# GRU scan, attention and expert layer: a shorter first step and a reordered split of the scan weights

**Trace summary.** The page is one execution under the profiler, slowest core; times in us unless marked ns, Lnnn a source line. Parts: engine busy times, 40 slices in busy tenths (PEclk is TensorE's granted clock), DMA queues, the critical chain, the costliest instruction groups (busy, mean ns, idle before and its releaser), DMA issues.

```text
span 533.4 us, 11305 instructions
## 1 busy us (share of the span) xinstructions
PE 515.9 (97%) x3512; PEld 463.4 (87%) x3512; DVE 327.0 (61%) x954; ACT 190.4 (36%) x610; POOL 47.8 (9%) x79
## 2 busy tenths in 40 slices
PE   6999999999999999998899999987999999999996
PEld 4999999999999999998688988865888888888885
DVE  3455555555565655545577676389666666666665
ACT  4345555545455555544434434231111111111110
POOL 2100000000000000000001002034111111111110
PEclk9999999999999999999999999999899999999999
DMA  7741010101001010000000000001000000000000
GB/s 241 235 173 41 20 40 20 39 20 39 10 10 39 20 39 0 28 4 0 2 0 1 0 0 0 1 0 42 20 30 21 20 26 23 20 20 29 20 20 29
DMA packets 17953, 17.87 MB, mean 34 GB/s; under 512 B 2312, under 2 KB 17168, under 8 KB 17936
## 3 DMA queue, kind: packets, MB, share of 16 engines
q1 hardware_dynamic: 17936, 17.66, 10.0%
HBM read 13.33 MB, written 4.19 MB: 33 GB/s over the span
## 4 chain that ended last, share of the span: by engine, by line
PE 91%; DVE 2%; ACT 2%; POOL 2%; DMA 1%; issue 1%; SPq 0%; DVEq 0%; POOLq 0%; ACTq 0%
PE bank L1226 31%; PE bank L1038 31%; PE bank L1034 14%; PE bank L1101 5%; PE bank L1174 3%; PE bank L1164 1%; PE bank L1144 1%; POOL xl L421 1%; PE bank L1120 1%; DMA rows<-in_w 1%; PE bank L1155 1%; PE bank L1239 1%; PE bank L1156 1%; PE bank L1136 1%; PE bank L1128 0%
## 5 line engine op out<-in xcount | busy, mean ns | idle before, releaser
L1038 PE MATMUL bank<-hT,u 128*128 (+1 forms) x1024 | 121.8, 272 | 1.4 <-DVE hT L753 1.4
L1038 PEld LDWEIGHTS bank<-hT,u 128*128 128x128 f32 x1024 | 120.0, 192 | 1.9 <-DVE hT L753 1.8
L1226 PE MATMUL bank<-we_hi,xh 128*128 128x512 f32 x256 | 102.9, 402 | 4.3 <-POOL xl L421 4.0
L1226 PE MATMUL bank<-we_lo,xh 128*128 128x512 f32 x256 | 101.8, 398 | 0.0
L1226 PE MATMUL bank<-we_hi,xl 128*128 128x512 f32 x256 | 101.6, 397 | 0.0
L949 DVE SCALAR_TENSOR_TENSOR acc_b<-bank,coef,acc_b 128x256 f32<-128x256 f32 x120 | 56.8, 477 | 36.4 <-ACT acc_b L586 36.4
L1038 PE MATMUL bank<-rh,u 128*128 128x64 f32 x512 | 67.6, 275 | 0.0
L1226 PEld LDWEIGHTS bank<-we_hi,xh 128*128 128x128 f32 x256 | 48.4, 189 | 16.5 <-POOL xl L421 4.4
L1038 PEld LDWEIGHTS bank<-rh,u 128*128 128x128 f32 x512 | 62.3, 192 | 0.0
L1034 PE MATMUL bank<-seq_hi,w_hi 128*128 (+1 forms) x192 | 59.2, 308 | 2.2 <-ACT bank L474 2.2
L1226 PEld LDWEIGHTS bank<-we_hi,xl 128*128 128x128 f32 x256 | 48.5, 189 | 11.8
(11 more groups left out here) (143 smaller groups left out, 642.3 us busy)
## 6 DMA issues: line engine op xcount, KB each, us to landing
stage<-in_xT SPq DMA_DIRECT2D x16, 256.0 KB, 2.5
rows<-in_x SPq DMA_DIRECT2D x4, 1024.0 KB, 10.1
out<-acc_a SPq DMA_DIRECT2D x32, 128.0 KB, 1.7
we_stage<-in_weT SPq DMA_DIRECT2D x8, 256.0 KB, 3.0
rows<-in_c SPq DMA_DIRECT2D x1, 768.0 KB, 4.3
rows<-in_w SPq DMA_DIRECT2D x2, 384.0 KB, 6.4
u<-in_u SPq DMA_DIRECT2D x1, 768.0 KB, 8.3
wqvk<-in_wqvk SPq DMA_DIRECT2D x1, 192.0 KB, 3.1
```

Of the source, the lines that this page charges most:

```text
L1038: return pe.matmul(gate_steps(gate, parity, m)[:, sl], u[:, k, gate * D + m * P:gate * D + (m + 1) * P], rhs, start=False, stop=(k == KC - ...
L1226: last = pe.matmul(banks[pair_banks[p][q]][:], x[:, p, k, :], w[:, k, cols], start=(n == 0), stop=(n == KC * SPLITS - 1))
```

**Old kernel.**

- median of 3 runs: 535.11 us (535.03 to 537.41)
- profiled execution: 535.23 us, span 533.4 us, granted TensorE clock 0.997
- busy share of the span: PE 97%, PEld 87%, DVE 61%, ACT 36%, POOL 9%
- first matmul that reads `seq_hi`, first that reads `u`: 12.07 us, 16.46 us
- `u` issued, and time to landing: 4.21 us, 8.3 us

**Task.**

```python
vz, vr, vh = video @ C_z + b_z, video @ C_r + b_r, video @ C + b   # 64 x 256 each
def step(h, xs):                       # h0 = 0, 64 steps
    xzt, xrt, xht = xs                 # x_t @ W_z, x_t @ W_r, x_t @ W
    z = sigmoid(xzt + h @ U_z + vz)
    r = sigmoid(xrt + h @ U_r + vr)
    hh = tanh(xht + r * h @ U + vh)
    return (1 - z) * h + z * hh
x = x + attention(all h)
x = x + experts(softmax-weighted x)    # top 2 of 8
```

**Patch.** The high part of the weights is made for the update gate and candidate columns first (512 of 768 columns of each chunk), and for the reset gate's columns after them; the low parts likewise. VectorE makes `v_term` and two of the seeds ahead of its low parts; ScalarE makes the other seed between its two high parts. GpSimd makes the low part of the first input group. Step 0 has no products with `u` and none of the reset and keep work: its hidden state is `update * cand`. TensorE makes the reset gate's input products of group 0 after those of the other two gates. The seeds of parity 1 come after step 0. Steps 1 to 3 each issue 12 products of group 1 (FILL + SPLITS) in place of the 9 of steps 0 to 3. The first eight steps are written out ahead of the loop on TensorE. A line "..." marks what is left out.

```diff
+        s_seed_first = [sem("s_seed_first0"), sem("s_seed_first1")]
+        s_wr_hi = sem("s_wr_hi")
+        s_wr_split = sem("s_wr_split")
         s_h = sem("s_h")
...
             sp.wait_ge(s_wsplit, KC)
+            sp.wait_ge(s_wr_split, 1)
             sp.wait_ge(s_vterm, 1)
...
+            pool.wait_ge(s_first_hi, 1)
+            pool.tensor_tensor(seq_lo[:, :, 0:GS * B], stage[:, 0, :, 0:GS * B], seq_hi[:, :, 0:GS * B].bitcast(F32),
+                               ALU.subtract).then_inc(s_first_split, 1)
+
             pool.memset(be_parts[:].bitcast(F32), 0.0).then_inc(s_be_clear, 1)
...
+            Z_H = slice(Z_GATE * D, (H_GATE + 1) * D)
+            R_COLS = slice(R_GATE * D, (R_GATE + 1) * D)
             act.wait_ge(s_first, 16)
...
                 act.wait_ge(s_w[k], 16)
-                act.copy(w_hi[:, k], w_raw[:, k]).then_inc(s_whi, 1)
+                act.copy(w_hi[:, k, Z_H], w_raw[:, k, Z_H]).then_inc(s_whi, 1)
+                if k == 0:
+                    act.wait_ge(s_opened, 1)
+                    act.wait_ge(s_vterm, 1)
+                    act.copy(reset_cand_bank(0, 0),
+                             v_term[:, R_GATE::H_GATE, 0].unsqueeze(2).to_broadcast([P, 2, GS, B])).then_inc(s_seed_first[0], 1)
+            act.copy(w_hi[:, :, R_COLS], w_raw[:, :, R_COLS]).then_inc(s_wr_hi, 1)
+            act.wait_ge(s_stage[1], 16)
+            act.copy(group(1)[0], stage[:, 1]).then_inc(s_hi, 1)
+
+            def first_step():
+
+                for m in range(KC):
+                    act.wait_ge(s_cgate, m + 1)
+                    act.activation(cand[:, m, :], gate_steps(H_GATE, 0, m)[:, 0], ACT.Tanh).then_inc(s_cand, 1)
+                act.wait_ge(s_zgate, 1)
+                act.activation(update[:], update_bank(0)[:, 0], ACT.Sigmoid).then_inc(s_z, 1)
+
             def input_high(i, parity):
...
-            act.wait_ge(s_stage[1], 16)
-            act.copy(group(1)[0], stage[:, 1]).then_inc(s_hi, 1)
-            act.wait_ge(s_vterm, 1)
-            act.wait_ge(s_opened, 1)
-            seed(0)
+            first_step()
             seed(1)
             def scan_step(i, s):
+                if isinstance(i, int) and i == 0 and s == 0:
+                    return
                 t = i * (2 * GS) + s
...
-            def seed(parity):
+            def update_seed(parity):
...
-
-            dve.wait_ge(s_first_hi, 1)
-            dve.tensor_tensor(seq_lo[:, :, 0:GS * B], stage[:, 0, :, 0:GS * B], seq_hi[:, :, 0:GS * B].bitcast(F32),
-                              ALU.subtract).then_inc(s_first_split, 1)
-            def weights_low(k):
-
-                dve.wait_ge(s_whi, k + 1)
-                dve.tensor_tensor(w_lo[:, k], w_raw[:, k], w_hi[:, k].bitcast(F32), ALU.subtract).then_inc(s_wsplit, 1)
-
-            weights_low(0)
...
                               ALU.add).then_inc(s_vterm, 1)
-            weights_low(1)
+            dve.wait_ge(s_opened, 1)
+            dve.wait_ge(s_vterm, 1)
+            update_seed(0)
+            dve.tensor_copy(reset_cand_bank(0, 1),
+                            v_term[:, R_GATE::H_GATE, 1].unsqueeze(2).to_broadcast([P, 2, GS, B])).then_inc(s_seed_first[1], 1)
+            for k in range(KC):
+                cols = slice(Z_GATE * D, (H_GATE + 1) * D)
+                dve.wait_ge(s_whi, k + 1)
+                dve.tensor_tensor(w_lo[:, k, cols], w_raw[:, k, cols], w_hi[:, k, cols].bitcast(F32),
+                                  ALU.subtract).then_inc(s_wsplit, 1)
+            cols = slice(R_GATE * D, (R_GATE + 1) * D)
+            dve.wait_ge(s_wr_hi, 1)
+            dve.tensor_tensor(w_lo[:, :, cols], w_raw[:, :, cols], w_hi[:, :, cols].bitcast(F32),
+                              ALU.subtract).then_inc(s_wr_split, 1)
+            dve.wait_ge(s_hi, 1)
+            hi, lo = group(1)
+            dve.tensor_tensor(lo, stage[:, 1], hi.bitcast(F32), ALU.subtract).then_inc(s_split, 1)
+            dve.wait_ge(s_z, 1)
+            for k in range(KC):
+                dve.wait_ge(s_cand, KC + k + 1)
+                dve.tensor_tensor(hT[:, k, B:2 * B], update[:, k, :], cand[:, k, :], ALU.mult).then_inc(s_h, 1)
...
-            dve.wait_ge(s_vterm, 1)
-            dve.wait_ge(s_opened, 1)
-            seed(0)
-            seed(1)
-            dve.wait_ge(s_hi, 1)
-            hi, lo = group(1)
-            dve.tensor_tensor(lo, stage[:, 1], hi.bitcast(F32), ALU.subtract).then_inc(s_split, 1)
+            update_seed(1)
             def scan_step(i, s):
+                if isinstance(i, int) and i == 0 and s == 0:
+                    return
                 t = i * (2 * GS) + s
...
                 for k in range(KC):
-                    dve.wait_ge(s_r, t * KC + (k + 1))
+                    dve.wait_ge(s_r, t * KC + (k + 1) - KC)
                     dve.tensor_tensor(rh[:, k, :], reset[:, k, :], h_old[:, k, :], ALU.mult).then_inc(s_rh, 1)
-                dve.wait_ge(s_keep, t + 1)
+                dve.wait_ge(s_keep, t)
                 dve.tensor_tensor(kept[:], keep[:], h_old, ALU.mult)
...
                     dve.tensor_tensor(zc[:, k, :], update[:, k, :], cand[:, k, :], ALU.mult).then_inc(s_zc, 1)
-                    dve.wait_ge(s_zc, t * KC + (k + 1))
+                    dve.wait_ge(s_zc, t * KC + (k + 1) - KC)
                     dve.tensor_tensor(h_new[:, k, :], zc[:, k, :], kept[:, k, :], ALU.add).then_inc(s_h, 1)
...
                     if s % GS == GS - 1 and not last_round:
-                        seed(parity)
+                        update_seed(parity)
...
-            def scan_eight(i, last_round):
-                for s in range(2 * GS):
+            def scan_eight(i, last_round, first=0):
+                for s in range(first, 2 * GS):
                     t = i * (2 * GS) + s
...
                     last.then_inc(s_zgate, 1)
-                    if sl == 0:
+                    if sl == 0 or s == first:
                         pieces = iter(())
...
-                            pe.wait_ge(s_seed_rh, (i * 2 + (parity + 2)) * KC)
+                            pe.wait_ge(s_seed_rh, (i * 2 + (parity + 1)) * KC)
                             pe.wait_ge(s_seed_z, i * 2 + (parity + 2))
...
                             if m == 0:
-                                pe.wait_ge(s_rh, t * KC + (k + 1))
+                                pe.wait_ge(s_rh, t * KC + (k + 1) - KC)
                             last = gate_product(H_GATE, parity, sl, m, k, rh[:, k, :])
                         last.then_inc(s_cgate, 1)
-                    issue(pieces, FILL)
-
-            pe.wait_ge(s_first_split, 1)
+                    issue(pieces, FILL if first == 0 or parity == 1 else FILL + SPLITS)
+
+            def first_terms(gate, m, k, w, x):
+
+                cols = slice(gate * D + m * P, gate * D + (m + 1) * P)
+                return pe.matmul(gate_steps(gate, 0, m), w[:, k, cols],
+                                 x[:, k, 0:GS * B].rearrange("p (s b) -> p s b", s=GS),
+                                 start=False, stop=False, skip_group_check=True)
+
+            needed_first = ((Z_GATE, 0), (Z_GATE, 1), (H_GATE, 0), (H_GATE, 1))
+            pe.wait_ge(s_seed_z, 1)
             for k in range(KC):
-                pe.wait_ge(s_wsplit, k + 1)
-                pieces = input_terms(0, 0, (k,))
-
-                for m in range(KC):
-                    pe.wait_ge(s_seed_rh, m + 1)
-                    issue(pieces, 2 * SPLITS)
-                pe.wait_ge(s_seed_z, 1)
-                issue(pieces, KC * SPLITS)
+                pe.wait_ge(s_whi, k + 1)
+                for gate, m in needed_first:
+                    if k == 0 and gate == H_GATE:
+                        pe.wait_ge(s_seed_first[m], 1)
+                    first_terms(gate, m, k, w_hi, seq_hi)
+                if k == 0:
+                    pe.wait_ge(s_first_split, 1)
+                for gate, m in needed_first:
+                    first_terms(gate, m, k, w_hi, seq_lo)
+            pe.wait_ge(s_wsplit, KC)
+            for m in range(KC):
+                for k in range(KC):
+                    last = first_terms(H_GATE, m, k, w_lo, seq_hi)
+                last.then_inc(s_cgate, 1)
+            for m in range(KC):
+                for k in range(KC):
+                    last = first_terms(Z_GATE, m, k, w_lo, seq_hi)
+            last.then_inc(s_zgate, 1)
+            pe.wait_ge(s_wr_split, 1)
+            for m in range(KC):
+                pe.wait_ge(s_cand, KC + m + 1)
+                for k in range(KC):
+                    for w, x in ((w_hi, seq_hi), (w_hi, seq_lo), (w_lo, seq_hi)):
+                        last = first_terms(R_GATE, m, k, w, x)
+                last.then_inc(s_rgate, 1)
             pe.wait_ge(s_u, 16)
-            with pe.Fori(0, T // (2 * GS) - 1) as i:
+            scan_eight(0, False, first=1)
+            with pe.Fori(1, T // (2 * GS) - 1) as i:
                 scan_eight(i, False)
```

**After the run.** Change in run time: -1.7%.

The kernel after takes 526.00 us (median of 6 runs, 525.84 to 528.55); the kernel before took 535.11 us beside it (6 runs, 534.66 to 537.41). The ratio is 0.983, with a 95% interval of 0.981 to 0.986: 9.1 us faster. The forecast was 530.5 us, in a range of 529.4 to 532.2 us; the gain is about twice the forecast. The profiled execution took 525.86 us.

What follows compares the result with a forecast made beforehand. TensorE was taken to bound the kernel: step 1 begins 6.0 us earlier, less 1.1 us of fill, net 4.8 us, with 0.2 us off for GpSimd slowing VectorE. Forecast 530.5 us, range 529.4 to 532.2 us.

Steps and rivals of the forecast that it cites:

- what comes later is bound by TensorE and unchanged: Everything after the start of step 1: taken as TensorE-bound, so the change gains only what it moves step 1, less fill.
- GpSimd's price: GpSimd's low part in the start: 907 ns for 256 columns, taken as 1.8 us for 512, ending at 10.1 us.
- an earlier v_term: Start of the kernel: v_term, which the start waits for, was to stand at about 9.2 us in place of 10.75 us.
- step 1 was to begin at 14.4 us: End of the start: step 1 begins near 14.4 us in place of 20.37 us, 6.0 us earlier.
- the low parts of the weights: Start, after two seeds to 10.5 us: two low parts of 512 columns end at 11.8 us; eight products need them.
- 1.1 us of fill products: Nine fill products of step 0, carried into steps 1 to 3 and not saved: minus 1.1 us.
- GpSimd's new subtraction of the first inputs: Start: GpSimd's low part runs beside VectorE and may slow it by some tenths; 0.2 us taken off the gain.
- The missing recurrent work: Step 0 on TensorE: its 24 recurrent products fall away, worth 2.6 us of the net gain.
- The stalls for new code: Eight written-out steps: TensorE fetches new code while inputs load; stalls of over 5 us would give 536 us.

**Why the prediction had the sign and missed the size.**

**Main cause.** The kernel became 9.1 us faster, where 4.6 us were forecast, because two gains came together. The edited start gives 4.0 us in the traces; with the stall taken out of both kernels by a wait on VectorE, the edit is worth 3.05 us by the medians and 3.6 us by the fastest runs. A stall of GpSimd, far from the edit, in the expert stage, went away with it: in the kernel before one subtraction of 128 x 256 numbers took 5.78 us, where the 30 of that stage have a median of 0.74 us, and TensorE stood idle for 4.0 us behind it and then ran 3 us at half clock. In the traces this stall costs 5.8 us: the bias product behind the delayed tile stands in the chain at 376.93 us before and 367.13 us after, 9.8 us apart, of which 4.0 us were there already. Some 0.5 us are given back by the end (the spans are 9.3 us apart), as in the kernel after TensorE then waits once for VectorE's sums, to 371.60 us.

**That it was the stall, and what the stall was, is shown.** Beside the slow subtraction VectorE ran two additions, then 16 sums that weight expert products kept in SBUF, then two additions again. With one wait for GpSimd put on VectorE in the middle of the 16 sums, and nothing of the start changed, the kernel before took 529.7 us in place of 536.0 us (5.3 us less by the fastest runs). GpSimd's subtraction ended 0.6 us after VectorE's last sum ahead of that wait. So it was not slow by itself: it was shut out while VectorE ran additions and sums with two SBUF inputs back to back. A single small fill on VectorE ahead of the sums (a memset of 128 x 64 numbers that nobody reads, 0.11 us) did as much: 530.1 us in place of 535.3 us.

**The step that failed: "what comes later is bound by TensorE and unchanged".** The forecast put the rest of the kernel at nothing without a row for it; that TensorE is busy for 97% of the span does not show it. The page had the line against it: 32 like subtractions with a mean of 907 ns. The forecast even used that mean as GpSimd's price. Behind it are a median of 0.74 us and one operation of 5.78 us: (5.78 - 0.74) / 32 is 0.16 us, which lifts the mean from 0.75 to 0.91 us. TensorE's waits listed the 4.0 us too.

**The start: 0.6 us too large, and its sum ran over the wrong wait.** That an earlier v_term would bring the input products forward was right. But step 1 was to begin at 14.4 us, counted from the low parts of the weights (forecast for 11.8 us, ready at 12.02 us), and began at 15.1 us. TensorE did not wait for the low parts: it reached the products that need them at 12.53 us, because its first input product started only at 10.29 us, behind the update gate's seed, and the 16 products before them held about 0.3 us of waiting for another seed. All 36 took 4.80 us. Being 5.28 us earlier, less 1.1 us of fill products, gives 4.2 us. In the kernel after, GpSimd's subtraction `wqvk_lo` (1.01 us) then met a sum that step 2 needs, which took 1.06 us in place of 0.22 us; steps 1 and 2 lost 0.47 us, where the kernel before lost 0.25 us. 4.2 - 0.47 + 0.25 = 3.98 us, and step 4 begins at 27.91 us where it began at 31.89 us. The forecast took 0.2 us off for GpSimd's new subtraction of the first inputs, put at 1.8 us; that one took 1.27 us and ended at 8.71 us, before VectorE's first operation there at 8.88 us.

**The missing recurrent work: right.** 2.6 us were forecast for the 24 products; with them put back on TensorE the kernel after took 528.5 us, 2.5 us more.

**The stalls for new code, named as the way to no gain, did not come.** The seven steps written out run at the pace of the loop: 2.63 us for 24 products, 1.48 us for twelve fill products.

**What stays open** is why GpSimd got its turn in the kernel after. That the change acted by shifting VectorE's sums against GpSimd's request by a part of a sum was tried and fell: with one such fill the sums of the kernel before stood at the very place at which it had stalled, 1.11 us ahead of the request, with no stall; and three fills in the kernel after put them at the corresponding place, 0.71 us ahead, with 526.0 us and no stall. What tells the eleven traces of this case apart is a break. The three in which GpSimd is shut out (the kernel before as it is, with an unrelated edit to the router that changed nothing, and with the wait, until the wait lets GpSimd in) have no gap from the first addition to the sum during which GpSimd asks. Each of the other eight has a fill there or, in every form of the kernel after, a gap of 0.15 us between the two additions (0.98 us for the pair in place of 0.75 us). With a break, GpSimd got in within one sum, though it asked some 2 us after the break. That the break is what lets GpSimd in was tried with fills alone, and why it would do so is not known. Where the gap of the kernel after comes from was not tried.

**What to carry to other kernels.**

Look at the spread of a group and at every single long wait of the bounding engine before calling the rest of a kernel unchanged: one outlier of 5 us hides in a mean of 32, and an edit elsewhere can remove or create it. A long row of VectorE operations with two SBUF inputs beside a GpSimd operation on which TensorE waits is such a place; a wait or a small operation in the row, where VectorE has time to spare, made this kernel 4.7 to 6.3 us faster by the medians. When a result is twice the forecast, find where in time the two traces part before explaining it by the edit.

**What the runs showed of the hardware.**

- GpSimd and VectorE held each other up where both worked on SBUF. A VectorE sum of 0.22 us took 1.06 us beside a GpSimd subtraction of 1.01 us; GpSimd's subtraction of 0.74 us took 5.78 us, while VectorE started 13 further operations with two SBUF inputs, one behind the other. The Trainium skill, page "SBUF — State Buffer", section "SBUF: two separate sides", has the shared port pair as an exclusive lock that whichever starts first holds for the whole instruction, a VectorE operation with two SBUF inputs beside a GpSimd operation that reads SBUF among them. The stretched sums agree with it. If the lock came free for GpSimd after each instruction, it would have waited for one sum at most, an estimate of 0.4 us from the distance of the sums in the trace; here, with no break in the row, it got no turn in 5 us, and the measurement decides.
- TensorE's granted clock fell to 0.50, the 1.2 GHz level, after 4.0 us of idle, from 373.2 to 376.2 us: products followed each other every 0.43 us in place of 0.23 us.
- The 24 condition products at the very start take 2.86 us in some executions and 5.36 us in others of kernels whose start is the same. In the kernel after with the wait, the granted clock was 0.67 from 5.5 to 11.0 us and 0.50 from 11.0 to 14.0 us, and they took 4.51 us; but in the kernel before with three fills the records show 1.00 from 6.0 to 11.4 us, where they took 5.35 us, so the cause of the long form is open. The timed runs of one kernel lie up to 3.2 us apart (534.63 to 537.83 us), so differences under 2 us of medians of four runs say little here.
